# Second gcn node stage: the product is added from its own PSUM bank, the norm's eps is scaled by the degree, and the row numbers are copied by ScalarE

## The chip, the cores and the metric

The kernel runs on one core of a Trainium2 chip. The metric is the device time of one execution in microseconds (us), as the median of several runs. Engines: PE is TensorE (PEld its weight loads), DVE is VectorE, ACT is ScalarE, POOL is GpSimd, SP is SyncE, which here only issues DMAs.

## The reference, cut to what matters

Four graph layers follow each other on 50000 nodes of 256 features, each with a residual and a layer norm without weights. The change is in the second half of the second layer (L1, a graph convolution applied twice):

```
def gcn_conv(x, W, src, dst, n):
    h = x @ W
    deg = segment_sum(ones, dst)
    dinv = where(deg > 0, rsqrt(deg), 0.0)
    msgs = h[src] * (dinv[src] * dinv[dst])[:, None]
    return segment_sum(msgs, dst)
...
src = concatenate([edge_index[0], loops]); dst = concatenate([edge_index[1], loops])
h = relu(gcn_conv(x, W1, src, dst, n))
return gcn_conv(h, W2, src, dst, n)
...
def _layernorm(x, eps=1e-05):
    return (x - mean(x)) / sqrt(var(x) + eps)
x = _layernorm(x + _L1_gnn_ref(x, edge_index, W1, W2))
```

Because of the loops every node has a degree of at least 1. The kernel keeps the rows that it gathers scaled by 1/root(degree) of the source, so z1 and z2 in HBM hold scaled rows. With s the summed neighbours plus the node's own row of z2, the stage computes, for each node, norm(root * z1 row + (s @ W2) / root), where root is the square root of the degree. A norm doesn't change when its row is multiplied by a number, if eps is multiplied by the number's square. Multiplied by root, the row is degree * z1 row + s @ W2, and its eps is degree * 1e-5.

## The kernel before, in words

The program is a row of blocks with a barrier between them. Each layer has an edge phase, which gathers rows by an index and writes running sums ("runs") to HBM, and a node phase (node_phase, a stage for short), which reads them back and multiplies by a weight. node_phase is called four times; kind is "gin", "gcn1", "gcn2" or "hop". The profile leaves numbers out of names, so gcn1_n and gcn2_n are both gcn_n. The stage changed is gcn2_n, from about 2810 us to about 3420 us of the span.

A stage has T = 392 tiles of 128 rows, in NG = 49 groups of G = 8 tiles. Buffers of groups (A, X, Y, O and the small factors) are rings of R = 4; the transposed tile hT and the PSUM banks hT_ps and out_ps are rings of 4 tiles. Each engine runs its own list in a fixed order; semaphores count tiles or groups. Groups are unrolled by four inside a hardware loop, except on POOL, whose list is written out whole.

For tile n of gcn2:

- POOL gathers the tile's rows of runs into A with an indirect DMA (gather, L137, for the first 32 tiles; gather_present, L143, for the other 360). Ahead of every fourth gather it waits until the adds of the four tiles that had these slots are done.
- SP issues for group g the load of X (z2 rows, L1499) and Y (z1 rows, L1534), 1024 KB each, and then the store of group g-3 (L1541, 1040 KB). The load waits until group g-4 is summed, the store until group g-3 is normed; both stand in one queue in the order of the code.
- DVE adds A (times a 0/1 factor) and X to h (add, L1687), then takes tile n-4 for the residual (L1703: Y times root plus the scaled product), then tile n-5 for bn_stats (L1713). Ahead of the residual of a group's tile 0 (which it reaches after the add of tile 4) it copies the row numbers of the group, as f32, into the last four columns of O (L1698). After tile 5 it computes the variances of the group before (ask, L1426 to L1431), after tile 6 scale and shift of the norm (finish, L1436 and L1439). At each group's start it copies the group's columns of three tables: present, root and dinv (L1669, L1671, L1672).
- PE transposes h of tile n (turn, two instructions, L1575), then multiplies tile n-2 (product, four instructions, L1588) into one half of an out_ps bank.
- ACT copies the transposed tile n from PSUM (L1637), then scales the product of tile n-3 by dinv from one half of its out_ps bank to the other (halve, L1618), then norms tile n-15 (norm, L1607). Once in a group it takes the roots (L1612).

The two waits of the residual and its operands are:

```
e.wait_ge(multiplied, n + 1)
ps = out_ps[t % RINGS][:, 0:PW]
if kind == "gcn2":
    e.wait_ge(halved, n + 1)
    e.scalar_tensor_tensor(out=O[b][:, t, 0:D], in0=Y[b][:, t, :],
                           scalar=factor[b][:, 1, t:t + 1], in1=out_ps[t % RINGS][:, D:2 * D],
                           op0=ALU.mult, op1=ALU.add).then_inc(summed, 1)
```

Of the kernel before, what the change touches and what calls it, by code (L numbers as in the profile page):

```python
# [18 lines left out]
F32 = mybir.dt.float32  # L19
# [4 lines left out]
ALU = mybir.AluOpType  # L24
ACT = mybir.ActivationFunctionType
AX = mybir.AxisListType
P = 128
# [66 lines left out]
def cols(table, g):  # L94
    return table[:, bass.ds(g * G, G)] if not isinstance(g, int) else table[:, g * G:(g + 1) * G]
# [1319 lines left out]
def behind(s, lag, step):  # L1415

    for t in range(lag):
        step(*back(s.NG, s.NG % R, t, lag))


def variance(e, chained, stats, small):

    mean2, diff, var = small[:, 0, :], small[:, 1, :], small[:, 2, :]
    e.tensor_tensor(out=mean2, in0=stats[:, :, 1], in1=stats[:, :, 4], op=ALU.add)  # L1426
    e.tensor_tensor(out=diff, in0=stats[:, :, 1], in1=stats[:, :, 4], op=ALU.subtract)
    chained(e.tensor_tensor(out=var, in0=stats[:, :, 2], in1=stats[:, :, 5], op=ALU.add))
    chained(e.tensor_tensor(out=diff, in0=diff, in1=diff, op=ALU.mult))
    chained(e.scalar_tensor_tensor(out=var, in0=diff, scalar=D / 4.0, in1=var, op0=ALU.mult, op1=ALU.add))  # L1430
    return e.tensor_scalar(var, var, 1.0 / D, EPS, ALU.mult, ALU.add)  # L1431


# [9 lines left out]
def node_phase(nc, c, name, kind, runs, end, x_in, out, weight, bias=None, y_in=None, ragged=0,  # L1443
# [20 lines left out]
    with ExitStack() as ctx:  # L1464
# [5 lines left out]
        def ring(n, shape, dt, k=R):  # L1470
# [12 lines left out]
        out_ps = [ctx.enter_context(nc.psum_tensor(f"{name}_out_ps{b}", [P, 512], F32)) for b in range(RINGS)]  # L1483
        factored, added, turned, copied, multiplied, summed = (
            sem("factored"), sem("added"), sem("turned"), sem("copied"), sem("multiplied"), sem("summed"))
        halved, measured, chain, root_asked, root_done, factors, normed = (
            sem("halved"), sem("measured"), sem("chain"), sem("root_asked"), sem("root_done"),
            sem("factors"), sem("normed"))
        got = got_semaphores(sem)
        loaded = [sem(f"loaded{b}") for b in range(R)]  # L1490
        put = [sem(f"put{b}") for b in range(R)]
# [16 lines left out]
        with nc.Block(no_gpsimd_drain=True) as block:  # L1508
# [93 lines left out]
            @block.scalar  # L1602
            def _(e):
                def norm(g, b, t):
                    if t == 0:
                        e.wait_ge(factors, g + 1)
                    e.activation(O[b][:, t, 0:D], O[b][:, t, 0:D], ACT.Identity, scale=scale[b][:, t:t + 1],  # L1607
                                 bias=shift[b][:, t:t + 1]).then_inc(normed, 1)

                def roots(g, b):  # L1610
                    e.wait_ge(root_asked, g + 1)
                    e.activation(small[b][:, 3, :], small[b][:, 2, :], ACT.Sqrt).then_inc(root_done, 1)  # L1612

                def halve(g, b, t):
                    n = g * G + t
                    e.wait_ge(multiplied, n + 1)
                    e.wait_ge(factored, g + 1)
                    e.activation(out_ps[t % RINGS][:, D:2 * D], out_ps[t % RINGS][:, 0:D], ACT.Copy,  # L1618
                                 scale=factor[b][:, 0, t:t + 1]).then_inc(halved, 1)

                def rectify(g, b, t):
                    n = g * G + t
                    if t == 0 and not first(g):
                        e.wait_ge(put[b], (g - b) * (16 // R))
                    e.wait_ge(multiplied, n + 1)
                    e.wait_ge(factored, g + 1)
                    e.activation(O[b][:, t, :], out_ps[t % RINGS][:, 0:D], ACT.Relu,
                                 scale=factor[b][:, 0, t:t + 1]).then_inc(normed, 1)

                def body(g, b):  # L1630
                    for t in range(G):
                        n = g * G + t
                        o = t % RINGS
                        e.wait_ge(turned, n + 1)
                        if not (first(g) and n < RINGS):
                            e.wait_ge(multiplied, n + 1 - RINGS)
                        e.activation(hT[o][:, :, :], hT_ps[o][:, 0:KC, :], ACT.Copy).then_inc(copied, 1)  # L1637
                        late = back(g, b, t, KEEP)
                        if late is not None and kind == "gcn1":
                            rectify(*late)  # L1640
                        if late is not None and kind == "gcn2":
                            halve(*late)
                        if normed_out:
                            late = back(g, b, t, NORM)
                            if late is not None:
                                norm(*late)
                            if t == LEAD + 1 and back(g, b, 0, G) is not None:
                                roots(*back(g, b, 0, G)[:2])

                if kind == "gin":  # L1650
                    e.activation(tables["root"][:, :], tables["degree"][:, :], ACT.Sqrt).then_inc(rooted, 1)
                run_groups(e, s, body)
                if kind in ("gcn1", "gcn2"):
                    behind(s, KEEP, rectify if kind == "gcn1" else halve)
                if normed_out:
                    for t in range(NORM):
                        if t == LEAD + 1:
                            roots(NG - 1, (NG - 1) % R)
                        norm(*back(NG, NG % R, t, NORM))

            @block.vector
            def _(e):
                def copy_factors(g, b):

                    if kind == "gcn1" and not first(g):
                        e.wait_ge(normed, (g - R + 1) * G)
                    name = {"gin": "dinv", "gcn1": "dinv2", "gcn2": "dinv"}[kind]
                    if present is not None:
                        e.tensor_copy(factor[b][:, 2, :], cols(present, g))  # L1669
                    if kind == "gcn2":  # L1670
                        e.tensor_copy(factor[b][:, 1, :], cols(tables["root"], g))  # L1671
                    e.tensor_copy(factor[b][:, 0, :], cols(tables[name], g)).then_inc(factored, 1)  # L1672

                def add(g, b, t):
# [16 lines left out]
                def residual(g, b, t):  # L1691
                    n = g * G + t
                    if t == 0 and not first(g):
                        e.wait_ge(put[b], (g - b) * (16 // R))
                    if hop:
                        wait_rows(e, got, g, b, t)
                    if t == 0 and next_end is not None:
                        e.tensor_copy(O[b][:, :, D:OW], cols(next_end, g).unsqueeze(2).broadcast_to([P, G, H]))  # L1698
                    e.wait_ge(multiplied, n + 1)
                    ps = out_ps[t % RINGS][:, 0:PW]  # L1700
                    if kind == "gcn2":
                        e.wait_ge(halved, n + 1)
                        e.scalar_tensor_tensor(out=O[b][:, t, 0:D], in0=Y[b][:, t, :],  # L1703
                                               scalar=factor[b][:, 1, t:t + 1], in1=out_ps[t % RINGS][:, D:2 * D],
                                               op0=ALU.mult, op1=ALU.add).then_inc(summed, 1)
                    else:
                        e.tensor_tensor(out=O[b][:, t, :], in0=ps, in1=(A if hop else X)[b][:, t, :],
                                        op=ALU.add).then_inc(summed, 1)
# [8 lines left out]
                def chained_from(g, k):  # L1717
                    def chained(ins):
                        k[0] += 1
                        ins.then_inc(chain, 1)  # L1720
                        e.wait_ge(chain, g * per + k[0])
                    return chained

                def ask(g, b):
                    e.wait_ge(measured, (g + 1) * G)
                    variance(e, chained_from(g, [0]), stats[b], small[b]).then_inc(root_asked, 1)

                def finish(g, b):
                    e.wait_ge(root_done, g + 1)
# [14 lines left out]
                def body(g, b):  # L1744
                    if summed_in:
                        copy_factors(g, b)
                    for t in range(G):
# [6 lines left out]
                        if normed_out:  # L1754
# [3 lines left out]
                            if back(g, b, 0, G) is not None:  # L1758
                                if t == LEAD + 1:
                                    ask(*back(g, b, 0, G)[:2])  # L1760
                                if t == LEAD + 2:
                                    finish(*back(g, b, 0, G)[:2])

                if kind == "gin":
                    e.reciprocal(out=tables["dinv2"][:, :], in_=tables["degree"][:, :])
                    e.wait_ge(rooted, 1)
                    e.reciprocal(out=tables["dinv"][:, :], in_=tables["root"][:, :]).then_inc(rooted, 1)
                    e.wait_ge(rooted, 2)
# [389 lines left out]
def gnn_stack(nc, a, out):  # L2158
# [6 lines left out]
    with ExitStack() as ctx:  # L2165
# [14 lines left out]
        def index_table(name):  # L2180
# [7 lines left out]
                  "fix_row": table("src_fix_row", I32, [P, 1]), "fix": table("src_fix", F32, [P, P])}  # L2188
        by_dst = {"unsorted": unsorted, "end": index_table("dst_end"), "other": index_table("dst_other"),
                  "same": table("dst_same", F32), "present": table("dst_present", F32), "degree": table("degree", F32),  # L2190
                  "root": table("root", F32), "dinv": table("dinv", F32), "dinv2": table("dinv2", F32),
                  "fix_row": table("dst_fix_row", I32, [P, 1]), "fix": table("dst_fix", F32, [P, P])}
        edge_src, edge_dst = index_table("edge_src"), index_table("edge_dst")
        hop_index = index_table("hop_index")
# [58 lines left out]
```

## Time and profile before

| | |
|---|---|
| median of 3 runs | 5971.35 us (5969.11 to 5982.18) |
| the profiled execution, its own time | 5976.05 us |
| its span, first to last instruction | 5974.4 us |
| mean granted TensorE clock over the span | 0.826 of full speed |
| DVE / POOL / PE / ACT busy over the span | 69% / 70% / 64% / 57% |
| the stage changed | about 2810 to 3420 us, 10% of the span |

Busy time of an engine is the union of its instructions. Two instructions that follow each other without a wait overlap in the records by some tens of ns, since the next one starts before the write of the last is acknowledged; so the distance from start to start is what an instruction costs its engine. DMA share is the mean busy share of the core's 16 DMA engines; in a window of one us it can read a little over 1. The clock is the one granted to TensorE: 1.00 is 2.4 GHz and 0.50 is 1.2 GHz.

### The profile page before, as it was taken

How to read it: one execution, taken by the hardware profiler on the slowest of the kernel's cores; microseconds unless marked ns; L12 is line 12 of the kernel's file. 1: busy time of each engine (PE TensorE's matmuls, PEld its weight loads, DVE VectorE, ACT ScalarE, POOL GpSimd, SP SyncE). 2: the span in 40 equal slices, each digit the busy share in tenths (PEclk: the TensorE clock that was granted, in tenths of full speed). 3: DMA queues.
4: the chain of work that ended last, by engine and by line, in shares of the span. 5: the costliest groups of instructions: out<-in, count | busy, mean ns of one | idle time of the engine just before them, and what ended most of it. 6: DMA issues, size and time to landing. Idle time of an engine off the chain costs nothing. (4 is left out here: it accounts for less than half of the span.)

```text
span 5974.4 us, 90835 instructions
## 1 busy us (share of the span) xinstructions
PE 3795.8 (64%) x17737; PEld 2742.0 (46%) x17737; DVE 4121.5 (69%) x12090; ACT 3394.3 (57%) x8743; POOL 4164.1 (70%) x4331
## 2 busy tenths in 40 slices
PE   5664599910028883000888799989988995666665
PEld 1110377710016662000555577767767774444443
DVE  9777688867752225776888766656656775767676
ACT  9783366633235553322888755556656774565655
POOL 0777677657777775776776477767767776777775
PEclk9655699955559996555999999999999997787887
DMA  0666699956679995666888688989989994545454
GB/s 6 205 209 210 198 295 298 292 190 202 207 224 285 286 290 199 202 209 223 304 313 317 257 312 318 318 289 321 316 267 306 321 323 153 162 154 163 152 166 132
DMA packets 387422, 1432.53 MB, mean 240 GB/s; under 512 B 100122, under 2 KB 156744, under 8 KB 281016
## 3 DMA queue, kind: packets, MB, share of 16 engines
q1 hardware_dynamic: 185832, 934.62, 42.9%
q0 software_dynamic: 201424, 496.26, 31.5%
q14 instruction: 131, 1.07, 0.1%
q8 instruction: 35, 0.57, 0.0%
HBM read 881.97 MB, written 569.45 MB: 243 GB/s over the span
## 5 line engine op out<-in xcount | busy, mean ns | idle before, releaser
L137 POOL DMA_INDIRECT gcn_e_rows<-z,dst_other x784 | 760.6, 970 | 332.5 <-issue 220.2
L1308 PE MATMUL hop_e_out_ps<-w_hop,hop_e_hT 128*128 128x260 f32 x3136 | 832.9, 389 | 0.0
L1588 PE MATMUL gcn_n_out_ps<-w_gcn,gcn_n_hT 128*128 128x256 f32 x3136 | 813.9, 383 | 0.0
L1125 ACT ACTIVATE gcn_e_run<-gcn_e_run_ps 128x256 f32<-128x256 f32 x784 | 300.2, 383 | 719.7 <-DVE gcn_e_run_ps L1098 688.8
L1192 PE MATMUL gcn_e_carry<-gcn_e_run,dst_fix 128*128 128x256 f32 x4 | 2.4, 716 | 1027.7 <-ACT gcn_e_run L1125 1027.7
L1308 PEld LDWEIGHTS hop_e_out_ps<-w_hop,hop_e_hT 128*128 128x128 f32 x3136 | 539.5, 192 | 65.7 <-ACT hop_e_hT L1340 10.8
L137 POOL DMA_INDIRECT gin_e_rows<-in_x,src_other x392 | 380.0, 969 | 271.1 <-POOLq L113 152.0
L1098 DVE SCALAR_TENSOR_TENSOR gcn_e_run_ps<-gcn_e_run_ps,gcn_e_flag,gcn_e_rows 128x256 f32<-128x256 f32 x784 | 386.4, 493 | 254.4 <-DMA gcn_e_rows<-z,dst_other 214.0
L1588 PEld LDWEIGHTS gcn_n_out_ps<-w_gcn,gcn_n_hT 128*128 128x128 f32 x3136 | 540.0, 192 | 41.4
L2018 PE MATMUL gat_out_ps<-w_gat,gat_hT 128*128 128x260 f32 x1568 | 529.5, 471 | 2.3 <-ACT gat_XT L2046 2.1
L1637 ACT ACTIVATE gcn_n_hT<-gcn_n_hT_ps 128x256 f32<-128x256 f32 x784 | 300.2, 383 | 389.8 <-PE gcn_n_hT_ps L1575 389.5
L137 POOL DMA_INDIRECT gcn_n_A<-runs,dst_end x424 | 408.8, 964 | 149.7 <-issue 121.1
L137 POOL DMA_INDIRECT hop_e_rows<-x,src_other x392 | 370.7, 946 | 177.9 <-issue 105.7
L137 POOL DMA_INDIRECT gin_n_A<-runs,src_end x392 | 382.1, 975 | 133.5 <-issue 109.5
L1192 PEld LDWEIGHTS gcn_e_carry<-gcn_e_run,dst_fix 128*128 128x128 f32 x4 | 1.0, 312 | 1028.5 <-ACT gcn_e_run L1125 1028.5
L143 POOL DMA_INDIRECT gcn_n_A<-runs,dst_end x360 | 369.0, 1025 | 145.6 <-issue 105.5
L137 POOL DMA_INDIRECT gat_A<-x,edge_dst x392 | 370.5, 945 | 141.9 <-issue 117.9
L1575 PE MATMUL gcn_n_hT_ps<-ident,gcn_n_h 128*128 128x128 f32 x1568 | 327.4, 291 | 215.0 <-DVE gcn_n_h L1687 111.3
L137 POOL DMA_INDIRECT hop_n_A<-hops,src_end x392 | 370.7, 946 | 123.2 <-issue 108.4
L137 POOL DMA_INDIRECT hop_e_rows<-runs,hop_index x392 | 370.7, 946 | 123.1 <-issue 109.4
L137 POOL DMA_INDIRECT gat_L<-scores,edge_src x392 | 369.9, 944 | 119.3 <-issue 119.3
L2029 PE MATMUL gat_hT_ps<-ident,gat_A 128*128 128x128 f32 x784 | 196.0, 340 | 384.7 <-DMA gat_L<-scores,edge_src 384.3
(370 smaller groups left out, 11322.0 us busy)
## 6 DMA issues: line engine op xcount, KB each, us to landing
gcn_n_X<-z SPq DMA_DIRECT2D x98, 1024.0 KB
runs<-gcn_e_run SPq DMA_DIRECT2D x96, 1024.0 KB
x<-gcn_n_O SPq DMA_DIRECT2D x49, 1040.0 KB
hop<-hop_e_made SPq DMA_DIRECT2D x49, 1040.0 KB
hop_e_first_made<-hop SPq DMA_DIRECT2D x49, 1040.0 KB
hops<-hop_e_made SPq DMA_DIRECT2D x49, 1040.0 KB
hop_n_X<-x SPq DMA_DIRECT2D x49, 1040.0 KB
z<-gin_n_O SPq DMA_DIRECT2D x49, 1024.0 KB
```

The costliest lines, as they stand in the source:

```text
L137: return e.indirect_dma_start(out=out, out_offset=None, in_=table, in_offset=bass.IndirectOffsetOnAxis(ap=index, axis=0))
L143: return e.indirect_dma_start(out=out, out_offset=None, in_=table, in_offset=bass.IndirectOffsetOnAxis(ap=index, axis=0), bounds_check=row ...
L1098: e.scalar_tensor_tensor(out=out, in0=before, scalar=flag[b][:, t:t + 1], in1=rows[b][:, t, :], op0=ALU.mult, op1=ALU.add).then_inc(summed, 1)
L1125: e.activation(run[b][:, t, :], run_ps[t % RUNS][:, 0:D], ACT.Copy).then_inc(copied, 1)
L1192: e.matmul(carry_ps[:, 0:D], tabs["fix"][:, :], run[(NG - 1) % R][:, G - 1, :], start=True, stop=True).then_inc(carried, 1)
L1308: last = e.matmul(out_ps[o][:, 0:WIDE], hT[t % RINGS][:, k, :], weight[:, k, :], start=(k == 0), stop=(k == KC - 1))
L1575: last = e.transpose(hT_ps[o][:, k, :], src[:, k * P:(k + 1) * P], c.ident[:, :])
L1588: last = e.matmul(dst, hT[o][:, k, :], weight[:, k, :], start=(k == 0 and bias is None), stop=(k == KC - 1))
L1637: e.activation(hT[o][:, :, :], hT_ps[o][:, 0:KC, :], ACT.Copy).then_inc(copied, 1)
L2018: last = e.matmul(out_ps[t % 2][:, 0:WIDE], hT[t % 2][:, k, :], weight[:, k, :], start=(k == 0), stop=(k == KC - 1))
L2029: last = e.transpose(hT_ps[t % 2][:, k, :], A[b][:, t, k * P:(k + 1) * P], c.ident[:, :])
```

## The change

- halve, its semaphore and its wait are gone. The residual reads the product from the half of the bank that PE wrote, and multiplies Y by the degree instead of by root.
- The group's factor copies on DVE are two instead of three: present and degree.
- The last instruction of the variance adds a table column, degree * 1e-5, instead of the constant. The table is made once, ahead of the first group, by one DVE instruction over 128x392 elements and a wait on it.
- The copy of the row numbers goes from DVE (ahead of the residual of a group's tile 0) to ACT (ahead of the norm of a group's tile 0, behind its wait on factors). The same happens to no other stage, since only gcn2_n has row numbers to write.

```
-def variance(e, chained, stats, small):
+def variance(e, chained, stats, small, eps=None):
...
+    if eps is not None:
+        return e.scalar_tensor_tensor(out=var, in0=var, scalar=1.0 / D, in1=eps, op0=ALU.mult, op1=ALU.add)
     return e.tensor_scalar(var, var, 1.0 / D, EPS, ALU.mult, ALU.add)
...
                 def norm(g, b, t):
                     if t == 0:
                         e.wait_ge(factors, g + 1)
+                        if next_end is not None:
+                            e.activation(O[b][:, :, D:OW], cols(next_end, g).unsqueeze(2).broadcast_to([P, G, H]), ACT.Copy)
...
-                def halve(g, b, t):
-                    n = g * G + t
-                    e.wait_ge(multiplied, n + 1)
-                    e.wait_ge(factored, g + 1)
-                    e.activation(out_ps[t % RINGS][:, D:2 * D], out_ps[t % RINGS][:, 0:D], ACT.Copy,
-                                 scale=factor[b][:, 0, t:t + 1]).then_inc(halved, 1)
...
-                        if late is not None and kind == "gcn2":
-                            halve(*late)
...
-                if kind in ("gcn1", "gcn2"):
-                    behind(s, KEEP, rectify if kind == "gcn1" else halve)
+                if kind == "gcn1":
+                    behind(s, KEEP, rectify)
...
-                    name = {"gin": "dinv", "gcn1": "dinv2", "gcn2": "dinv"}[kind]
+                    name = {"gin": "dinv", "gcn1": "dinv2", "gcn2": "degree"}[kind]
...
-                    if kind == "gcn2":
-                        e.tensor_copy(factor[b][:, 1, :], cols(tables["root"], g))
...
-                    if t == 0 and next_end is not None:
-                        e.tensor_copy(O[b][:, :, D:OW], cols(next_end, g).unsqueeze(2).broadcast_to([P, G, H]))
                     e.wait_ge(multiplied, n + 1)
                     ps = out_ps[t % RINGS][:, 0:PW]
                     if kind == "gcn2":
-                        e.wait_ge(halved, n + 1)
+
                         e.scalar_tensor_tensor(out=O[b][:, t, 0:D], in0=Y[b][:, t, :],
-                                               scalar=factor[b][:, 1, t:t + 1], in1=out_ps[t % RINGS][:, D:2 * D],
+                                               scalar=factor[b][:, 0, t:t + 1], in1=ps,
                                                op0=ALU.mult, op1=ALU.add).then_inc(summed, 1)
...
-                    variance(e, chained_from(g, [0]), stats[b], small[b]).then_inc(root_asked, 1)
+                    variance(e, chained_from(g, [0]), stats[b], small[b],
+                             cols(tables["eps"], g) if kind == "gcn2" else None).then_inc(root_asked, 1)
...
+                if kind == "gcn2":
+                    e.tensor_scalar(tables["eps"][:, :], tables["degree"][:, :], EPS, None, ALU.mult).then_inc(eps_made, 1)
+                    e.wait_ge(eps_made, 1)
```

## Rows read from the trace of the kernel before

**Rows 1.** Windows: busy us (instructions) of PE, PEld, DVE, ACT, POOL; clock, DMA share, GB/s

```profile
2900.00:3000.00 100.00, 81.85 (x396) 56.64 (x396) 89.74 (x301) 81.36 (x207) 77.44 (x75) 1.00 0.87 317
```

**Rows 2.** Timeline of SP's queue: the first store, one in the middle, the loop's last

```profile
2857.01 0.34 SPq L1541 DMA_DIRECT2D x<-gcn_n_O  x1
...
3098.48 0.36 SPq L1541 DMA_DIRECT2D x<-gcn_n_O  x1
...
3384.39 0.35 SPq L1541 DMA_DIRECT2D x<-gcn_n_O  x1
```

**Rows 3.** Waits, 2820 to 3415 us: total us, times, longest us

```profile
DVE gcn_n_O L1703 <- PE gcn_n_out_ps L1588: 44.2, 145, 0.9
POOL gcn_n_A L143 <- DVE gcn_n_h L1687: 40.1, 47, 1.4
...
DVE gcn_n_h L1687 <- DMA gcn_n_A<-runs,dst_end: 4.6, 5, 1.9
...
DVE gcn_n_O L1703 <- ACT gcn_n_out_ps L1618: 1.8, 3, 0.8
```

**Rows 4.** Timeline around one waiting residual: start us, us, engine, line, operation

```profile
3101.16 1.03 PE L1588 MATMUL gcn_n_out_ps<-w_gcn,gcn_n_hT 128*128 128x256 f32 x4
...
3101.89 0.47 DVE L1687 SCALAR_TENSOR_TENSOR gcn_n_h<-gcn_n_A,gcn_n_factor,gcn_n_X 128x256 f32<-128x256 f32 x1
...
3102.76 1.03 PE L1588 MATMUL gcn_n_out_ps<-w_gcn,gcn_n_hT 128*128 128x256 f32 x4
...
3103.04 0.38 ACT L1637 ACTIVATE gcn_n_hT<-gcn_n_hT_ps 128x256 f32<-128x256 f32 x1 [0.35 <-PE gcn_n_hT_ps L1575]
3103.32 0.45 ACT L1618 ACTIVATE gcn_n_out_ps<-gcn_n_out_ps,gcn_n_factor 128x256 f32<-128x256 f32 x1
...
3103.87 0.48 DVE L1703 SCALAR_TENSOR_TENSOR gcn_n_O<-gcn_n_Y,gcn_n_factor,gcn_n_out_ps 128x256 f32<-128x256 f32 x1 [0.39 <-PE gcn_n_out_ps L1588]
```

**Rows 5.** Timeline of DVE: steps without a wait, and one with

```profile
2860.39 0.47 DVE L1687 SCALAR_TENSOR_TENSOR gcn_n_h<-gcn_n_A,gcn_n_factor,gcn_n_X 128x256 f32<-128x256 f32 x1
2860.78 0.48 DVE L1703 SCALAR_TENSOR_TENSOR gcn_n_O<-gcn_n_Y,gcn_n_factor,gcn_n_out_ps 128x256 f32<-128x256 f32 x1
...
2861.51 0.47 DVE L1687 SCALAR_TENSOR_TENSOR gcn_n_h<-gcn_n_A,gcn_n_factor,gcn_n_X 128x256 f32<-128x256 f32 x1
2862.22 0.48 DVE L1703 SCALAR_TENSOR_TENSOR gcn_n_O<-gcn_n_Y,gcn_n_factor,gcn_n_out_ps 128x256 f32<-128x256 f32 x1 [0.24 <-PE gcn_n_out_ps L1588]
...
2863.34 0.17 DVE L1698 CAST gcn_n_O<-src_end 128x32 f32<-128x32 int32 x1
2863.42 0.47 DVE L1703 SCALAR_TENSOR_TENSOR gcn_n_O<-gcn_n_Y,gcn_n_factor,gcn_n_out_ps 128x256 f32<-128x256 f32 x1
...
2868.99 0.17 DVE L1671 COPY gcn_n_factor<-root 128x8 f32 x1
2869.06 0.17 DVE L1672 COPY gcn_n_factor<-dinv 128x8 f32 x1
```

**Rows 6.** Groups by line, a small ACT instruction: busy us, mean ns, idle before

```profile
L1612 ACT ACTIVATE gcn_n_small<-gcn_n_small 128x8 f32<-128x8 f32 x49 | 10.2, 208 | 5.7 <-DVE gcn_n_small L1431 2.0
```

**Rows 7.** Timeline of DVE: the stage's first two adds, and a group's first add

```profile
2820.96 0.88 DVE L1687 SCALAR_TENSOR_TENSOR gcn_n_h<-gcn_n_A,gcn_n_factor,gcn_n_X 128x256 f32<-128x256 f32 x2 [10.43 <-DMA gcn_n_Y<-z]
...
3111.03 0.48 DVE L1687 SCALAR_TENSOR_TENSOR gcn_n_h<-gcn_n_A,gcn_n_factor,gcn_n_X 128x256 f32<-128x256 f32 x1
```

**Rows 8.** One tile's view, adds and 360 gathers: min/median/max ns, first and last start

```profile
L1687 DVE SCALAR_TENSOR_TENSOR gcn_n_h<-gcn_n_A,gcn_n_factor,gcn_n_X x392: 460/470/554, 2821.0 to 3407.0; 128x256 f32<-128x256 f32 x196
L143 POOL DMA_INDIRECT gcn_n_A<-runs,dst_end x360: 992/998/1259, 2851.6 to 3364.8; - x180
```

**Rows 9.** Windows with the DMA share, columns as in rows 1: gcn2_n, then hop_n

```profile
3109.00:3110.00 1.00, 0.86 (x4) 0.41 (x3) 0.96 (x5) 0.97 (x3) 0.37 (x1) 1.00 0.21 60
...
4750.00:4900.00 150.00, 136.15 (x728) 112.21 (x727) 110.95 (x409) 106.80 (x258) 113.46 (x121) 1.00 1.02 325
```

**Rows 10.** DMA totals of 2820 to 3415 us

```profile
DMA packets 39279, 180.90 MB, mean 304 GB/s; under 512 B 9207, under 2 KB 11681, under 8 KB 20974
```

More of the change, by code:

```diff
@@ L1485, in node_phase @@
             sem("factored"), sem("added"), sem("turned"), sem("copied"), sem("multiplied"), sem("summed"))
-        halved, measured, chain, root_asked, root_done, factors, normed = (
-            sem("halved"), sem("measured"), sem("chain"), sem("root_asked"), sem("root_done"),
-            sem("factors"), sem("normed"))
+        measured, chain, root_asked, root_done, factors, normed = (
+            sem("measured"), sem("chain"), sem("root_asked"), sem("root_done"), sem("factors"), sem("normed"))
+        eps_made = sem("eps_made") if kind == "gcn2" else None
         got = got_semaphores(sem)
@@ L2190, in gnn_stack @@
                   "same": table("dst_same", F32), "present": table("dst_present", F32), "degree": table("degree", F32),
-                  "root": table("root", F32), "dinv": table("dinv", F32), "dinv2": table("dinv2", F32),
+                  "root": table("root", F32), "eps": table("eps", F32), "dinv": table("dinv", F32), "dinv2": table("dinv2", F32),
                   "fix_row": table("dst_fix_row", I32, [P, 1]), "fix": table("dst_fix", F32, [P, P])}
```

## The prediction

> **What bounds the kernel now.** I read the slices of the span first: only the stage gcn2_n is touched, and barriers stand on both sides of it, so what it gains or loses goes one to one into the time. Then its windows: in a stretch of 100 us DVE is busy 89.74, PE 81.85, ACT 81.36, POOL 77.44 and the DMA engines 0.87, at a granted clock of 1.00 (2.4 GHz) [rows 1]. No engine is full, so something holds them in turn. The period of a group is (3384.39 - 2857.01) / 44 = 11.99 us [rows 2], or 1.50 us for a tile.
>
> Next the waits. On DVE the residual (L1703) waits 46.0 us in 148 places, and 44.2 of it are put down to PE's product [rows 3]. I don't believe the name. The residual that starts at 3103.87 follows the add of a group's tile 3, so it is that of the group before's tile 7. PE multiplies two tiles behind its transposes: this product is the one of 3101.16 to 3102.19, over 1.7 us earlier. The product that ends at 3103.79 belongs to the next tile. What ended 0.10 us ahead of the residual is ACT's halve, 3103.32 to 3103.77 [rows 4], and it is the right tile: ACT halves three tiles behind its copies. So the residual hangs on a chain that begins with DVE's own add of 3101.89: add, transpose, copy (3103.04), halve, residual. The profile names PE because another product ends at the same moment. POOL in its turn waits 40.1 us for DVE's adds [rows 3]: it is ahead and throttled, and no bound.
>
> **The change part by part.**
>
> halve goes. The residual then needs only the product, done 1.7 us before it in the case above. From start to start a step without a wait is 0.39 us from add to residual; one with a noted idle of 0.24 us is 0.71, so it loses 0.32, or 0.08 more than its idle, since two instructions in a row overlap by that much [rows 5]. Gain: 46.0 + 148 x 0.08 = 57.8 us. ACT loses 392 instructions of 0.45 us from an order in which nothing else waits; its norms, and with them the stores, come some 0.3 us earlier after the add that starts them.
>
> The copy of the row numbers leaves DVE: 0.08 us from start to start [rows 5], 49 times, 3.9 us. On ACT I have no row for this form; the nearest is the root over 128x8, 0.21 us [rows 6], at most the 0.45 of a halve [rows 4]. Either way 10 to 22 us in an engine that has lost 176 us: nothing. It stands behind the wait on factors, ahead of eight norms; the store of that group comes later by at most those 0.45 us. The Trainium skill (ScalarE: Activation LUTs, Rules for kernel authors) speaks against it: elementwise arithmetic belongs on VectorE, which is faster for each element. Followed here, it would keep the 3.9 us on the engine that is the bound; the busy shares [rows 1] are what decides.
>
> One factor copy less: 0.07 us [rows 5] x 49 = 3.4 us. The multiplication by degree instead of root, and the variance's last instruction with a tensor in place of a constant (128x8 both), cost nothing that I can tell: between minus and plus 0.03 us x 49, so 1.5 us either way. The eps table, one instruction over 392 columns, is no longer than a 256-column residual times 1.5, some 0.7 us with its wait; DVE sits idle 10.43 us there until the first loads land [rows 7]. Hidden.
>
> Sum on DVE: 57.8 + 3.9 + 3.4 = 65 us.
>
> **What is late next.** Take off three things. First, in the first two groups DVE waits for gathers, which share the DMA engines with 8 MB of loads (4.6 us, 5 times [rows 3]); the residual's waits there only move to the gathers: 3 us back. Second, POOL. Before it is throttled it makes 75 gathers in 100 us [rows 1], 10.67 us for a group. DVE is busy 0.897 of 11.99 us [rows 1, 2], 10.76 for a group, less 0.15 for the two copies gone, 10.6. The two are level. POOL starts the 360 gathers at 2851.6 [rows 8], so at 1.333 us each it issues the last at 3331.6, while DVE's last add moves from 3407.0 [rows 8] to about 3345. It is not the bound, but has only 13 us left at the end. Third, the loads. The store at 3098.48 [rows 2] and the loads behind it end when the DMA share falls to 0.21, at about 3109 [rows 9]; they are needed at 3111.03 [rows 7], 12.55 us after the store's issue. That stretch is about ten tiles of DVE: it loses 10 x 57.8 / 392 = 1.5 us, and gets back the 0.3 by which the store comes earlier, so 11.3 us stand against the 10.5 that the batch takes. The margin falls from 2 to 0.8 us. I take 4 us for chance waits of both kinds. That leaves 65 - 3 - 4 = 58 us.
>
> The DMA engines carry 180.90 MB in 49 groups [rows 10], 3.69 MB each. 317 GB/s at a share of 0.87 [rows 1] means 364 at a full one, so 10.1 us for a group: below DVE's 10.6. The Trainium skill (DMA: Bandwidth & Descriptors, Bandwidth, Measured) has 1 MB transfers at 341 GB/s; by that figure the estimate is 10.8 us for a group, and the stage would give back some 5 to 8 us of the 58. The trace shows no such ceiling in this stage.
>
> The profiled execution took 5976.05 us with a span of 5974.4; the median of the runs is 4.7 us lower. The sum is a difference inside the span, so I put it on the median: 5971.35 - 58 = 5913.
>
> **The rivals.**
>
> DMA becomes the bound. In hop_n the share is 1.02 at 325 GB/s [rows 9], so full engines may carry no more than that. 3.69 MB at 325 GB/s is 11.36 us for a group; 0.63 us x 46 = 29 us gained, 5942. For it: the pattern of loads and stores is alike. Against it: gcn2 moves 317 already with engines idle about 2 us of every 12, and hop_n gathers more of its bytes. Chance 0.15.
>
> POOL becomes the bound. When it isn't throttled some gathers take longer than the median 0.998, up to 1.259 [rows 8]. At a mean of 1.40 us from start to start the last would be issued at 2851.6 + 360 x 1.40 = 3355.6, land some 5 us later, and the last add would be at about 3361 instead of 3345: 46 us gained less 3, 5928. Chance 0.12.
>
> The profile's name is right, and the change doesn't remove the wait. If PE's product is what the residual waits for, 46 us stay and only 3.9 + 3.4 = 7 us go: 5964. Against it stand the tile numbers of rows 4. Chance 0.05.
>
> Slower: POOL's gathers stretch as DVE's pauses go. Should each take the longest seen, 1.259 + 0.30 between two = 1.56 us, the last would be issued at 2851.6 + 561.6 = 3413, and the last add at about 3418 instead of 3407: 11 us slower, and with the stores' tail some 14, 5985. It decides from a mean of 1.53 us a gather on. The median in the unthrottled part is far below. Chance 0.02.
>
> **How the numbers follow.** Forecast, DVE nearly without waits: 0.66; DMA 0.15; POOL 0.12; no removal 0.05; slower 0.02. The low end is the sum without any new wait, 65 us, and the small unknowns: 5904. The high end takes in both rivals with a bound moved: 5942. About 0.2% (12 us) is what a measurement of this kernel can tell from no change. Faster by more: 0.66 + 0.15 + 0.12 = 0.93. Within: 0.05. Slower: 0.02.
>
> **What would show it.** The residual's waits (L1703) should fall from 46 us to under 6, with no halve between. The distance of stores in SP's queue should be 10.6 to 10.8 us instead of 11.99; 11.3 with a DMA share near 1.0 would be the DMA rival. POOL should wait little for DVE, and its last gather start at about 3335. DVE should be busy over 96 of 100 us, the DMA share 0.95 or more, and waits of the adds on loads (X, Y) or gathers should stay under 5 us after the first 30. The copy of row numbers should stand on ACT at 0.2 to 0.3 us. I am wrong if the residuals still wait with halve gone, or if the period stays over 11.4.

## The result, and the profile after

The changed kernel takes 5927.25 us (median of 6 runs, 5921.68 to 5933.41), the kernel before 5976.07 (median of 6, the three known and three more). The ratio is 0.9918, with a 95% interval of 0.9908 to 0.9928: 49 us faster, where 58 were forecast. The time lies in the stated range, 14 us above the point; 4.7 of these 14 are the median of before, which is 5976.07 with the further runs and was 5971.35 when the forecast was made.

The span of the profiled execution falls from 5974.4 to 5925.7 us. In what follows "the stage" is the time from the start of its first add to that of its last: 3407.0 - 2821.0 = 586.0 us before [rows 8], and now, by the view of the tile A (median durations in ns in the middle, then first and last start):

```profile
L1680 DVE SCALAR_TENSOR_TENSOR gcn_n_h<-gcn_n_A,gcn_n_factor,gcn_n_X x392: 456/468/542, 2817.5 to 3351.2; 128x256 f32<-128x256 f32 x196
L143 POOL DMA_INDIRECT gcn_n_A<-runs,dst_end x360: 994/998/1305, 2847.9 to 3330.2; - x180
```

533.7 us, so 52.3 less. The line numbers have moved: the add is L1680, the residual L1694, bn_stats L1704, the copy on PE's way L1634.

The waits of the stage after (total us, times, longest), of those that answer to [rows 3]:

```profile
POOL gcn_n_A L143 <- issue: 105.5, 346, 0.3
...
DVE gcn_n_h L1680 <- DMA gcn_n_Y<-z: 20.7, 16, 10.3
...
ACT gcn_n_small L1616 <- DVE gcn_n_small L1432: 16.1, 49, 1.3
...
DVE gcn_n_h L1680 <- DMA gcn_n_A<-runs,dst_end: 8.1, 7, 2.4
...
POOL gcn_n_A L143 <- DVE gcn_n_h L1680: 4.3, 14, 0.3
...
DVE gcn_n_h L1680 <- DVE gcn_n_factor L1665: 3.7, 17, 0.3
```

The residual is gone from the list: 46.0 us became 0.2. POOL's wait for DVE went from 40.1 to 4.3 us, since DVE no longer lags behind the gathers. What is new is the add's wait for the loads: before, 10.6 us in 2 places, nearly all of it the stage's start; now 16 places. The groups of the add, before and after, have all of its idle time (busy us, mean ns, then idle us and what ended it):

```profile
L1687 DVE SCALAR_TENSOR_TENSOR gcn_n_h<-gcn_n_A,gcn_n_factor,gcn_n_X 128x256 f32<-128x256 f32 x392 | 186.2, 475 | 23.6 <-DMA gcn_n_Y<-z 10.6 <-DMA gcn_n_A<-runs,dst_end 4.6 <-DVE gcn_n_factor L1672 4.5
L1680 DVE SCALAR_TENSOR_TENSOR gcn_n_h<-gcn_n_A,gcn_n_factor,gcn_n_X 128x256 f32<-128x256 f32 x392 | 185.7, 474 | 34.3 <-DMA gcn_n_Y<-z 20.7 <-DMA gcn_n_A<-runs,dst_end 8.1 <-DVE gcn_n_factor L1665 3.7
```

The windows (busy us and instructions of PE, PEld, DVE, ACT, POOL; clock, DMA share, GB/s), against [rows 1]:

```profile
2900.00:3000.00 100.00, 87.40 (x449) 64.39 (x447) 95.06 (x315) 67.83 (x168) 77.07 (x76) 1.00 0.93 345
3200.00:3300.00 100.00, 86.67 (x442) 63.52 (x440) 94.91 (x315) 67.22 (x167) 77.44 (x75) 1.00 0.95 346
```

DVE is busy 95 of 100 us instead of 89.7, ACT 67 to 68 instead of 81, and the DMA engines move 345 GB/s instead of 317. A stretch of the timeline after, one tile's turn:

```profile
3006.62 1.03 PE L1590 MATMUL gcn_n_out_ps<-w_gcn,gcn_n_hT 128*128 128x256 f32 x4
3006.87 0.47 DVE L1680 SCALAR_TENSOR_TENSOR gcn_n_h<-gcn_n_A,gcn_n_factor,gcn_n_X 128x256 f32<-128x256 f32 x1
3006.90 0.38 ACT L1634 ACTIVATE gcn_n_hT<-gcn_n_hT_ps 128x256 f32<-128x256 f32 x1 [0.65 <-PE gcn_n_hT_ps L1577]
3007.18 0.59 ACT L1611 ACTIVATE gcn_n_O<-gcn_n_O,gcn_n_shift,gcn_n_scale 128x256 f32<-128x256 f32 x1
3007.26 0.47 DVE L1694 SCALAR_TENSOR_TENSOR gcn_n_O<-gcn_n_Y,gcn_n_factor,gcn_n_out_ps 128x256 f32<-128x256 f32 x1
```

The residual of 3007.26 starts 0.39 us after the add, the distance of a step without a wait, while a product that ends only at 3007.65 is still running on PE. It waits for an earlier one.

Where the rest of the forecast gain went shows in two places. One is a load that is late (timeline of DVE and SP's queue):

```profile
3026.14 0.35 SPq L1543 DMA_DIRECT2D x<-gcn_n_O  x1
3027.04 0.33 SPq L1501 DMA_DIRECT2D gcn_n_X<-z  x1
3027.47 1.26 SPq L1536 DMA_DIRECT2D gcn_n_Y<-z  x1
...
3037.45 0.16 DVE L1665 COPY gcn_n_factor<-degree 128x8 f32 x1
...
3038.95 0.48 DVE L1680 SCALAR_TENSOR_TENSOR gcn_n_h<-gcn_n_A,gcn_n_factor,gcn_n_X 128x256 f32<-128x256 f32 x1 [1.34 <-DMA gcn_n_Y<-z]
```

Y is issued 1.33 us after the store, where it is about 1.0 in the middle of a loop's turn, and the first add of its group stands until it lands, 11.5 us after its issue. Of the 15 late adds behind the stage's first, 8 belong to loads issued at such a turn, which comes once in four groups. The 15 start 11.6 to 13.5 us after the store ahead of their loads was issued. The other is the variance's last instruction: first for the stage's first group, then for a later one, then its group over the stage with the row of before (L1431) ahead of it, and last what the view of its line shows of DVE's own queue:

```profile
2839.03 0.17 DVE L1430 SCALAR_TENSOR_TENSOR gcn_n_small<-gcn_n_small 128x8 f32<-128x8 f32 x1
2839.24 0.17 DVE L1432 SCALAR_TENSOR_TENSOR gcn_n_small<-gcn_n_small,eps 128x8 f32<-128x8 f32 x1
...
3002.38 0.17 DVE L1430 SCALAR_TENSOR_TENSOR gcn_n_small<-gcn_n_small 128x8 f32<-128x8 f32 x1
3002.67 0.17 DVE L1432 SCALAR_TENSOR_TENSOR gcn_n_small<-gcn_n_small,eps 128x8 f32<-128x8 f32 x1
```

```profile
L1431 DVE TENSOR_SCALAR gcn_n_small<-gcn_n_small 128x8 f32<-128x8 f32 x49 | 8.4, 172 | 1.7
L1430 DVE SCALAR_TENSOR_TENSOR gcn_n_small<-gcn_n_small 128x8 f32<-128x8 f32 x49 | 8.2, 167 | 1.7
L1432 DVE SCALAR_TENSOR_TENSOR gcn_n_small<-gcn_n_small,eps 128x8 f32<-128x8 f32 x49 | 8.2, 167 | 5.9
```

```profile
L1432 DVEq ALU_OP  x33: 40/40/40, 2883.0 to 3339.0; - x33
L1432 DVEq FUSED_REGOPS  x11: 46/46/53, 2871.6 to 3306.8; - x11
```

In the loop it is 0.29 to 0.30 us from start to start instead of 0.20, with 5.9 us of idle time ahead of the 49 of them; the row of before, L1431, had 1.7. The instances in the unrolled groups ahead of and behind the hardware loop, five in all, keep to 0.20. The other 44, each inside the loop, have one register instruction of 40 to 53 ns ahead of them on DVE's own queue (33 + 11).

### The profile page after: what moved, and what is told of

It reads as the page before. It is cut to its first block and busy times, and to the rows that moved or that the text cites. A ratio compares the mean times of both kernels' runs of the same rounds, so it can differ in the third digit from the quotient of the medians.

```text
span 5925.7 us, 89623 instructions
## 1 busy us (share of the span) xinstructions
PE 3777.7 (64%) x17737; PEld 2752.9 (46%) x17737; DVE 4100.7 (69%) x11993; ACT 3268.9 (55%) x8400; POOL 4176.5 (70%) x4331
## 5 line engine op out<-in xcount | busy, mean ns | idle before, releaser
L1634 ACT ACTIVATE gcn_n_hT<-gcn_n_hT_ps 128x256 f32<-128x256 f32 x784 | 300.4, 383 | 449.3 <-PE gcn_n_hT_ps L1577 443.1
```

## The experiments

All numbers of the stage are from one profiled execution each, first add to last add. The kernel of e2 was profiled twice, in sessions in which the kernel before took 5979.6 and 5938.5 us: 527.7 and 528.7 us. From this one repeat I take it that a difference of 3 us between two profiles means something, and that one of 1 us doesn't.

**e1: only the place of halve in ScalarE's order.** On the kernel before:

```
                         o = t % RINGS
+                        late = back(g, b, t, KEEP)
+                        if late is not None and kind == "gcn2":
+                            halve(*late)
                         e.wait_ge(turned, n + 1)
...
                         e.activation(hT[o][:, :, :], hT_ps[o][:, 0:KC, :], ACT.Copy).then_inc(copied, 1)
                         late = back(g, b, t, KEEP)
                         if late is not None and kind == "gcn1":
                             rectify(*late)
-                        if late is not None and kind == "gcn2":
-                            halve(*late)
```

> The kernel before with one thing moved: ScalarE scales the product of tile n-3 (halve) ahead of its copy of the transposed tile n instead of behind it. Nothing is left out; the residual still waits for halve. Theory A (the residual hung on DVE's own add of two steps before, through transpose, copy and halve): the 46 us of waits of the residual fall to under 8, the adds of the stage take about 535 us from first to last instead of 586, and the time falls by 40 to 50 us, nearly as with the whole change. Theory B (the residual waits for PE's product, as the profile names it): the 46 us stay and the time stays within 5 us of before. Theory C (ScalarE's 176 us of halves are what costs, wherever they stand): the time stays as well, since the work is all there.

Measured: 5928.9 us, ratio 0.9913 (0.9894 to 0.9931). The view of the tile A and the residual's waits:

```profile
L1687 DVE SCALAR_TENSOR_TENSOR gcn_n_h<-gcn_n_A,gcn_n_factor,gcn_n_X x392: 460/472/524, 2817.2 to 3349.7; 128x256 f32<-128x256 f32 x196
```

```profile
DVE gcn_n_O L1703 <- ACT gcn_n_out_ps L1618: 1.2, 2, 0.7
```

The stage takes 532.5 us, 53.5 less than before, with all 392 halves still on ScalarE and the residual still waiting for each. The timeline shows the new order:

```profile
3005.09 0.45 ACT L1618 ACTIVATE gcn_n_out_ps<-gcn_n_out_ps,gcn_n_factor 128x256 f32<-128x256 f32 x1
3005.16 0.48 DVE L1703 SCALAR_TENSOR_TENSOR gcn_n_O<-gcn_n_Y,gcn_n_factor,gcn_n_out_ps 128x256 f32<-128x256 f32 x1
...
3005.89 0.47 DVE L1687 SCALAR_TENSOR_TENSOR gcn_n_h<-gcn_n_A,gcn_n_factor,gcn_n_X 128x256 f32<-128x256 f32 x1
3005.92 0.38 ACT L1640 ACTIVATE gcn_n_hT<-gcn_n_hT_ps 128x256 f32<-128x256 f32 x1 [0.39 <-PE gcn_n_hT_ps L1575]
```

The halve of 3005.09 runs while ScalarE would otherwise wait for the transposed tile until 3005.92. So the chain through the copy was the cause, neither PE's product (theory B) nor the amount of ScalarE work (theory C).

**e2: the loads ahead of the newest store.** On the kernel after, for gcn2 alone:

```
+                lag = 4 if kind == "gcn2" else 3
...
-                    late = back(g, b, 0, 3 * G)
+                    late = back(g, b, 0, lag * G)
...
-                for k in (3, 2, 1):
+                for k in range(lag, 0, -1):
                     store(NG - k, (NG - k) % R)
```

> The kernel after; in the changed stage SP puts the store of group g-4 behind the load of group g instead of that of g-3, so the loads of X and Y no longer stand behind the newest store and are issued about 8 tiles earlier. Theory A (some 10 us of what the forecast missed is loads that come late, because they stand behind a store): the waits of the add on Y fall from 20.7 us to the 10.4 of the stage's start, the adds take about 524 us instead of 533.7. Theory B (the DMA engines are the bound at 0.94 to 0.95): the waits only move, to gathers or to Y elsewhere, and the stage stays at 533 us. In the whole time 10 us is 0.17%, so the stage's length in the profile is what tells them apart.

Measured: 5916.63 us, ratio 0.9892 (0.9875 to 0.9908), stage 527.7 us. The waits of the add:

```profile
DVE gcn_n_h L1681 <- DMA gcn_n_Y<-z: 10.0, 1, 10.0
DVE gcn_n_h L1681 <- DMA gcn_n_A<-runs,dst_end: 9.4, 9, 2.5
```

Every late load is gone but the stage's first. The stage gains 6 us, not the 10 expected; waits on gathers took back 1.3, and where the other 3 went isn't shown; it is no more than two profiles can tell. The DMA engines go to a share of 0.96 and 351 GB/s, so they weren't full at 0.94; the loads were late because of their place in the queue.

**e3: the row numbers copied by DVE again**, on the kernel after (the copy stands ahead of the residual of tile 0, as in the kernel before, and not in norm).

> The kernel after with the copy of the row numbers back on DVE ahead of the residual of tile 0. Forecast's term: 0.08 us x 49 = 3.9 us longer on DVE, the stage's adds 537.6 us instead of 533.7. Rival (loads are the bound in part, so a slower DVE only shortens the wait for Y): 0 to 2 us longer, and the waits on Y fall. The whole time moves by less than a measurement tells.

Measured: 5921.03 us, ratio 0.9907 (0.989 to 0.9923), stage 2816.3 to 3351.7, 535.4 us: 1.7 us longer, and the waits for Y fall from 20.7 us to 16.7. This is the rival's outcome: with loads at their margin a slower DVE finds them landed. e9 tries the same copy where no load is late.

**e4: ScalarE's work without the wait.** On the kernel after; the added copies write a scratch tile.

```
+        idle = sb("idle", [P, G, D], F32) if kind == "gcn2" else None
...
+                        if kind == "gcn2":
+                            e.activation(idle[:, t, :], c.onesT[:, 0:D], ACT.Copy)
```

> The kernel after with 392 copies of 128x256 on ScalarE added where halve stood, from a constant to a scratch tile, with no waits and read by nobody. It separates halve's work from the wait on it. Theory A (only the wait cost, and ScalarE has slack): the residual's waits stay at 0; the stores come some 0.3 to 0.4 us later after their add, so if the loads behind them are at their margin the waits on Y grow from 20.7 to some 25 to 35 us and the stage from 533.7 to 538 to 548 us. Theory B (ScalarE's work is free altogether): 533 to 535 us. Theory C (the work was what cost): near 580 us.

Measured: 5923.38 us, ratio 0.9901 (0.9884 to 0.9917), stage 2820.4 to 3355.4, 535.0 us; waits for Y 23.4 us in 28 places instead of 20.7 in 16. ScalarE is busy 341 of 400 us (2900 to 3300), more than the 328 of before, and the stage is 1.3 us longer, which two profiles can't tell from nothing. The number of late loads nearly doubles, but each is short; the stores come 0.4 us later behind their group's last residual (17.15 instead of 16.75 us, medians), which fits theory A. The halves' 176 us of work were worth next to nothing: the stage is where theory B had it.

**e5: eps from the group's own degrees**, on e2. The table eps and its instruction are left out, with the same result for every row:

```
-        return e.scalar_tensor_tensor(out=var, in0=var, scalar=1.0 / D, in1=eps, op0=ALU.mult, op1=ALU.add)
+        return e.scalar_tensor_tensor(out=var, in0=eps, scalar=D * EPS, in1=var, op0=ALU.mult, op1=ALU.add)
...
-                             cols(tables["eps"], g) if kind == "gcn2" else None).then_inc(root_asked, 1)
+                             factor[b][:, 0, :] if kind == "gcn2" else None).then_inc(root_asked, 1)
...
-                    e.activation(small[b][:, 3, :], small[b][:, 2, :], ACT.Sqrt).then_inc(root_done, 1)
+                    e.activation(small[b][:, 3, :], small[b][:, 2, :], ACT.Sqrt,
+                                 scale=1.0 / D if kind == "gcn2" else 1.0).then_inc(root_done, 1)
```

> The kernel of e2 (loads early) with the eps of the norm taken from the group's own copy of the degrees: the variance's last instruction is degree * (256e-5) + var from a tile at a fixed address, and the root is taken with a scale of 1/256; the eps table isn't made. Theory A (the 0.12 us that DVE is idle ahead of this instruction in each group comes from its operand, a table column whose address a loop register gives, read at the end of a chain of waits): the idle falls from 5.8 to about 1.7 us, start to start from 0.29 to about 0.20, and the stage's adds from 527.7 to about 523.5 us. Theory B (it comes from two tensor operands in place of one): idle and stage as in e2.

Measured: 5910.67 us, ratio 0.9888 (0.9872 to 0.9905), stage 2812.8 to 3337.7, 524.9 us, 2.8 less than e2 and 3.3 less than the mean of its two profiles. The group of the instruction from 2810 to 3340 us:

```profile
L1432 DVE SCALAR_TENSOR_TENSOR gcn_n_small<-gcn_n_factor,gcn_n_small 128x8 f32<-128x8 f32 x48 | 8.0, 166 | 1.6
```

The idle time falls from 5.8 to 1.6 us although the instruction still has two tensor operands. So it belonged to the operand out of a table at the loop register's address (theory A). The edit also swaps the two operands, but the swap isn't needed for it: with the order unchanged, the five instances outside the loop in the kernel after lose nothing either. The lost time goes with the register instruction ahead of each instance in the loop; in e5 none stands at this line.

**e6: the factor copies a group ahead**, on e2.

```
-                    if summed_in:
+                    ahead = kind == "gcn2"
+                    if summed_in and not ahead:
                         copy_factors(g, b)
                     for t in range(G):
+                        if t == 2 and ahead and not (isinstance(g, int) and g == NG - 1):
+                            copy_factors(g + 1, (b + 1) % R)
...
+                if kind == "gcn2":
+                    copy_factors(0, 0)
```

> The kernel of e2 with DVE's two factor copies of group g+1 made ahead of the third add of group g instead of right ahead of their first reader. In e2 the first add of a group starts 0.28 us or more after the last copy, against 0.07 for copies in a row. Theory A (that distance is DVE waiting for its own copy, and DVE alone is the bound now): the idle on the factors (2.8 us) goes, and the stage's adds fall by 0.2 x 49 = 10 us to about 518. Theory B (POOL or the DMA engines are the bound from here): waits on gathers grow past 9.4 us and the stage stays above 523.

Measured: 5912.09 us, ratio 0.9889 (0.9872 to 0.9905), stage 2820.7 to 3341.1, 520.4 us: 7.3 less than e2 of the 10 expected. The idle time on the factors is gone, and the waits on gathers grow from 9.4 us to 13.7, in 11 places instead of 9. Both theories hold in part.

**e7: all three**, the edits of e2, e5 and e6 together.

> Loads early, eps in place and factors ahead together on the kernel after; the full computation. Theory A (DVE bound): 527.7 - 4 - 10 = 514 us from first to last add, the time 20 us below the kernel after, a ratio to before of 0.988 or less. Theory B: POOL needs 1.335 us a gather, some 481 us for the 360 from about 38 us after the first add minus the 8 it starts earlier, so the last add can't come before some 515 us; with the DMA engines at a share of 0.96 already, waits on gathers or loads take back what DVE gives, and it ends at 518 to 524.

Measured: 5913.18 us, ratio 0.9892 (0.9876 to 0.9909), stage 2814.7 to 3333.9, 519.2 us. Theory B:

```profile
DVE gcn_n_h L1682 <- DMA gcn_n_A<-runs,dst_end: 17.5, 22, 2.4
```

```profile
L143 POOL DMA_INDIRECT gcn_n_A<-runs,dst_end x360: 994/998/1314, 2845.4 to 3325.0; - x180
```

POOL starts the 360 gathers at one in 1.336 us, 10.7 us for a group, and now DVE waits for them. Of the 14 us that the two further edits should bring to e2, the stage shows 8.5. The last add comes 8.9 us after the last gather starts; in e2 it was 16.9, after the change alone 21.0, and before it 42.2 [rows 8]. Of the 22 places where the add waits for a gather, 12 lie behind 3100 us, where e2 has none. So POOL is the next bound, from about the middle of the stage on.

**e8: the loads early in the kernel before.**

> The kernel before with only the loads early, as in e2. Theory A (loads had a margin of 2 us before the change and none after): the stage stays at 586 us, the residual's waits at 46. Theory B (the loads' place costs 6 to 10 us by itself): 576 to 580 us.

Measured: 5982.41 us, ratio 1.0002 (0.9992 to 1.0011), stage 2817.4 to 3404.6, 587.2 us, the residual's waits 43.8 + 1.7 us. Theory A: the same edit that gains 6 us of the stage after the change gains nothing before it.

**e9: loads early, row numbers on DVE.** The edits of e2 and e3 together.

> The kernel of e2 (loads early) with the copy of the row numbers back on DVE. Here no load is late, so DVE's own work should show in full. Forecast's term: 0.08 us x 49, so the stage's adds take 527.7 + 3.9 = 531.6 us. Rival (in e3 it was 1.7 us because the copy really costs less, not because a wait for Y gave it back): 529 to 530.

This run and the next two were made in another session, in which the kernel before took 5938.46 us. Measured: 5885.04 us, ratio 0.9908 (0.9892 to 0.9925), stage 2794.6 to 3325.5, 530.9 us. Against the mean of e2 and e11, 528.2, the copy costs 2.7 us: more than e3's 1.7, less than the forecast's 3.9, and at the limit of what two profiles can tell. It lies between the forecast's 531.6 and the rival's 529 to 530, and doesn't decide between them.

**e10: halve first and loads early on the kernel before**, the edits of e1 and e2.

> The kernel before with halve ahead of the copy on ScalarE (e1) and the loads early (e2), and nothing else of the change. If the wait on halve's place was all that the change removed on the path, and the rest of it (copies moved, eps from a table) nets to nothing, then this one's adds take what e2's take, 527.7 us, within 3. If the rest is worth its 7.3 us of DVE work less 4.2 for the eps operand, it is 531; if the halves' 176 us of ScalarE work cost something once the loads are no excuse, 535 or more.

Measured: 5887.95 us, ratio 0.9917 (0.99 to 0.9933), stage 2784.8 to 3314.7, 529.9 us. That is 1.7 us more than the 528.2 of e2 and e11, which have the whole change: all the rest of the change, the copies gone from DVE, the eps operand and 176 us less on ScalarE, is worth some 2 us, which two profiles can't tell from nothing, nor from the 3 of the second theory (531). The third, 535 or more, is out.

**e11: e2 once more.**

> The kernel of e2 once more, for how far the stage's length in one profile repeats: 527.7 us within 1.5 if differences of 3 us between profiles mean something; more than 3 off if they don't.

Measured: 5878.49 us, ratio 0.99 (0.988 to 0.992), stage 2781.1 to 3309.8, 528.7 us against 527.7.

## Why the prediction was right, and where it was off

**The reading of the wait was right, and it carries the whole gain.** The step that refused the profile's name and put halve in its place is shown by e1: with halve a few instructions earlier and nothing else changed, 46 us of waits became 1.2. The size was right too. From start to start, the steps to the residual add up to 214.6 us in the trace before and 152.3 after; 4.2 of the difference are the copy of the row numbers, and 58.1 are left against the 57.8 of the forecast. In e1 the stage fell by 53.5 us, while it paid 5.5 us more to late loads and 2.1 more to gathers.

**"I take 4 us for chance waits of both kinds" is the term that was mis-sized.** The prediction had the loads' margin falling from 2 to 0.8 us and called what was left chance. Measured, the waits for Y alone grew by 10.1 us. The waits for gathers grew by 3.5, all in the first three groups: these the forecast had as a term of its own, at 3. The time that the loads have was right: in the case shown, store to need is some 11.5 us (3026.14 to 3037.6), where 11.3 was reckoned. What failed is the 10.5 us for a store and its loads, read from one batch: the late ones took 11.6 to 13.5, and the kernel before already had one of 13.1, the second of its two late adds. At each turn of the loop a further 0.34 us are gone, since the loads are issued that much later behind their store: more than half of the late adds stand there. e2 and e8 show both halves of it: the loads' place costs 6 us after the change and nothing before.

**"Between minus and plus 0.03 us x 49" for the variance's last instruction was mis-sized.** It lost 0.09 us a group on average, 4.2 us in idle time; e5 gave 2.8 us of stage back. The forecast gives no row for its bound. The duration did stay where it was (172 and 167 ns); the loss is ahead of the instruction, with the register instruction that the loop needs for the table's column.

**The copy of the row numbers** was put at 3.9 us and is 2.7 in e9 and 1.7 where loads are late (e3); neither is further from 3.9 than two profiles can differ. Its cost on ScalarE was right: a mean of 220 ns, and e4 shows that far more work there costs 1.3 us. The Trainium skill (ScalarE: Activation LUTs, Rules for kernel authors) sends relu, max, min, add and mul to VectorE rather than ScalarE, as up to about 3 times faster for each element in bf16. Here the instruction is a copy from int32 to f32, and the speed of one element doesn't decide: DVE is busy 95 of 100 us and ScalarE 68.

The add's idle time as a whole grew by 10.7 us (23.6 to 34.3): 13.6 for loads and gathers, less 2.9 of other short waits that shrank. The terms of DVE now add up to -57.8 - 7.3 + 10.7 + 4.2 = -50.2 us, and the stage fell by 52.3; the 2 us between them are less than two profiles can tell. Outside the stage the span grew by 3.6 us. hop_n alone, whose code is the same, grew by more: from its first gather to the first of the next stage 4958.4 - 4445.8 = 512.6 us before and 4908.8 - 4390.3 = 518.5 after; over the experiments it is between 507.5 and 522.3, whatever the kernel. So this part isn't the change's.

**The rivals.** DMA as the bound at 325 GB/s fell: the stage moves 345 GB/s, and over 360 in stretches of e7. The estimate from the Trainium skill's 341 GB/s for 1 MB transfers (DMA: Bandwidth & Descriptors, Bandwidth, Measured), 10.8 us for a group, lies beside the measured (3330.55 - 2852.46) / 44 = 10.87, but not for its reason: e2 and e5 move 349 to 357 GB/s. POOL as the bound is not what holds this kernel, at 1.34 us a gather where the rival needed 1.40, but it is what holds the second half of e7. The profile's name for the wait was wrong. Nothing was slower.

**The signs named ahead.** Right: the residual's waits, no halve, the last gather (3330.2, where some 3335 was said), POOL's wait for DVE, the copy's 0.22 us. Missed: stores every 10.87 us instead of 10.6 to 10.8, DVE busy 95 instead of over 96, a DMA share of 0.93 to 0.95 instead of 0.95 or more, and, after the first 30 us, 10.4 us of waits on loads instead of under 5 on loads and gathers together.

**A version that is ahead of both** is e5: 5910.67 us, 0.9888 of before (0.9872 to 0.9905) against 0.9918 (0.9908 to 0.9928) for the change as it was made. e2, e6 and e7 can't be told from it in the whole time.

## What to carry to other kernels

When a wait is put down to an engine, check the tile number of the instruction that is said to end it: here a product of the next tile ended 0.08 us before the waiting residual began and took the blame for an ACTIVATE that ended 0.10 us before it. An instruction in the middle of an in-order list inherits the wait of what stands ahead of it, so before work is removed, try it one place earlier: that alone gave the whole 53 us of the stage. And when a stage's period shrinks, count again the margin of every transfer that stands behind a store in one queue, at the loop's edge and against the slowest batch in the trace, not against one or on average.

## What the runs showed of the hardware

At the end of a chain of waits, a DVE instruction of 128x8 stood behind 0.13 us of idle time when one operand was a table column at a loop register's address (44 times, each with a register instruction of 40 to 53 ns ahead of it on DVE's own queue), and behind 0.03 us outside the loop or when the operand was a tile at a fixed address (e5: 1.6 us over the stage, where e2 had 5.8), with the same duration of 167 ns. The gathers of POOL kept to a mean of 1.33 to 1.35 us from start to start in every kernel in which they weren't throttled, whether DVE was busy 95 or 98 of 100 us.
